# Projections and V in the order in which x and Wv arrive, own places for three residual tiles, and two expert chunks loaded later

### What is the reference?

```
x = layernorm(x + attention(x))      # 16 heads of 64, causal, D = 1024, S = 2048
logits = x @ w_router                # 8 experts, top-1
sel, wgt = argmax(softmax(logits)), its probability
for e in 8 experts:                  # F = 4096
    y = relu(x @ w1[e] + b1[e]) @ w2[e] + b2[e]
    out += (sel == e) * wgt * y
x = layernorm(x + out)
```

### What was edited?

Wv is two tensors, one for each half of the heads, and each half is loaded behind a group of x (x0, Wv half 0, x1, Wv half 1, x2, x3). Projections and V items are ordered by the groups that they read. The score pieces of a group start at fixed items (`PIECE_AT`): the first group's at item 4, with the wait for the buffers' fill that stood at item 8. GpSimd splits four projections, starts four weight casts, and splits the other four. In the second stage tiles 13, 14 and 15 get places inside the ring's chunk 3 and are loaded at the start of the stage; tiles 11 and 12 are loaded two iterations earlier. Chunks 3 and 6, which were issued at the start of the stage and behind the last scatter, are both issued once the first expert's rows have landed.

```diff
-    Wv = V(131072, BF16, 8, 1024)
+    Wv = [V(131072 + 8192 * i, BF16, 8, 512) for i in range(2)]
...
     x1t = [V(o, F32, XW) for o in (late, 180224, 65536, 69696, 73856, 114688, 118848, 123008,
-                                   163840, 168000, 172160, late, 180224, 114688, 118848, 123008)]
-    X_AFTER = {11: 0, 12: 1, 13: 5, 14: 6, 15: 7}
+                                   163840, 168000, 172160, late, 180224, 49152, 53312, 57472)]
+    X_AFTER = {11: 0, 12: 1}
...
-    ITEMS = ([("p", n) for n in range(8)] + [("v", n) for n in range(32)]
-             + [("p", n) for n in range(8, 16)])
-    ROWS0 = {14: 0, 22: 1, 34: 2}
-    NI = len(ITEMS)
+    V_ORDER = ([(tk, 0) for tk in range(8)] + [(tk, 1) for tk in range(8)]
+               + [(tk, half) for tk in range(8, 16) for half in range(2)])
+    ITEMS = [("p", 0), ("p", 1)] + [("v", n) for n in range(4)]
+    ITEMS += [("p", 2), ("p", 3)] + [("v", n) for n in range(4, 16)]
+    ITEMS += [("p", 4), ("p", 5)] + [("v", n) for n in range(16, 24)]
+    ITEMS += [("p", 6), ("p", 7)] + [("v", n) for n in range(24, 32)]
+    ITEMS += [("p", n) for n in range(8, 16)]
+
+    PIECE_AT = {}
+    for i in range(NP):
+        g = PIECES[i][0] // 4
+        lo, hi = ((4, 6), (10, 18), (22, 32), (32, 47))[g]
+        of_g = [k for k in range(NP) if PIECES[k][0] // 4 == g]
+        PIECE_AT.setdefault(lo + (hi - lo) * of_g.index(i) // len(of_g), []).append(i)
+    ROWS0 = {10: 0, 22: 1, 36: 2}
...
                 if tg == 0:
+                    gp.dma_start(bv_row, bv_h[:, :]).then_inc(s_bvl, 16)
+                if tg < 2:
+                    gp.dma_start(Wv[tg].rearrange("p a b -> p (a b)"), wv_h[tg]).then_inc(
+                        s_wvl[tg], 16)
...
-            for n in range(8):
+            for n in range(4):
+                split_heads(n)
+            for i in range(4):
+                cast_weights(i)
+            for n in range(4, 8):
                 split_heads(n)
             load_wqk(2)
-            gp.wait_ge(s_vp, 1)
-            for i in range(4):
-                cast_weights(i)
-            gp.wait_ge(s_vp, 24)
-            for i in range(4, 8):
+            for i in range(4, 7):
                 cast_weights(i)
...
             for i, (what, n) in enumerate(ITEMS):
-                if i == 8:
-                    t.wait_ge(s_init, 1)
-                if i >= 8:
-                    for k in pieces_of(i - 8):
-                        s_piece(k)
+                for k in PIECE_AT.get(i, []):
+                    if k == 0:
+                        t.wait_ge(s_init, 1)
+                    s_piece(k)
...
-            gp.wait_ge(s_x[6], 16)
-            load_w(3)
             for k in range(NTC):
                 gp.wait_ge(s_row, 3 * (k + 1))
...
                     load_w(1)
+
+            gp.wait_ge(s_xr[0], 32)
+            load_w(3)
             load_w(6)
...
-            for k in range(5, 11):
+            for k in list(range(5, 11)) + [13, 14, 15]:
                 a.dma_start(x1t[k][:, 0:1024], x_t[k]).then_inc(s_x[k], 16)
...
-                k = i + 3
+                k = i + 5
                 if k in X_AFTER:
```

More of the change, by code:

```diff
@@ L101, in build_nc @@
     wqk_h = nc.dram_tensor("wqk", [8, 128, 2048], F32, kind="ExternalInput")
-    wv_h = nc.dram_tensor("wv", [128, 8192], F32, kind="ExternalInput")
+    wv_h = nc.dram_tensor("wv", [2, 128, 4096], F32, kind="ExternalInput")
     wo_h = nc.dram_tensor("wo", [128, 8192], F32, kind="ExternalInput")
@@ L218, in build_nc @@
     s_wl = [sem("wqk_loaded0"), sem("wqk_loaded1")]
-    s_wvl, s_wol = sem("wv_loaded"), sem("wo_loaded")
+    s_wvl, s_wol = [sem("wv_loaded0"), sem("wv_loaded1")], sem("wo_loaded")
     s_pj, s_pje, s_qk = sem("proj_mm"), sem("proj_evacuated"), sem("qk_ready")
@@ L285, in _ @@
                 if tg == 0:
+                    gp.dma_start(bv_row, bv_h[:, :]).then_inc(s_bvl, 16)
+                if tg < 2:
+                    gp.dma_start(Wv[tg].rearrange("p a b -> p (a b)"), wv_h[tg]).then_inc(
+                        s_wvl[tg], 16)
+                if tg == 0:
                     gp.memset(identb[:, :], 0.0)
@@ L292, in _ @@
                     gp.memset(ones_row[:, :], 1.0).then_inc(s_const, 1)
-            gp.dma_start(bv_row, bv_h[:, :]).then_inc(s_bvl, 16)
-            gp.dma_start(Wv.rearrange("p a b -> p (a b)"), wv_h[:, :]).then_inc(s_wvl, 16)
             load_wqk(1)
@@ L324, in _ @@
                 split_heads(n)
-            ncv = 8
+            ncv = 7
             for s in range(8 * NU):
@@ L398, in v_item @@
             def v_item(n, ps):
-                tk, half = divmod(n, 2)
+                tk, half = V_ORDER[n]
                 if n == 0:
-                    t.wait_ge(s_wvl, 16)
                     t.wait_ge(s_bvl, 16)
+                if n in (0, 8):
+                    t.wait_ge(s_wvl[half], 16)
+                if half == 0 and tk % 4 == 0:
+                    t.wait_ge(s_xl[tk // 4], 16)
                 for dc in range(NDC):
                     t.matmul(ps, XT[:, tk // 4, dc, tk % 4 * 128:(tk % 4 + 1) * 128],
-                             Wv[:, dc, half * 512:(half + 1) * 512], start=(dc == 0), stop=False)
+                             Wv[half][:, dc, :], start=(dc == 0), stop=False)
                 t.matmul(ps, ones_row[:, :], bv_row[:, half * 512:(half + 1) * 512],
@@ L936, in _ @@
         def _(v):
-            for k in range(1, 11):
+            for k in list(range(1, 11)) + [13, 14, 15]:
                 v.memset(x1t[k][:, 1026:1028], 0.0)
@@ L1235 @@
         "wv": np.ascontiguousarray(
-            wv.reshape(8, 128, Dm).transpose(1, 0, 2)).reshape(128, 8192),
+            wv.reshape(8, 128, 2, 512).transpose(2, 1, 0, 3)).reshape(2, 128, 4096),
         "wo": np.ascontiguousarray(
```

### Where does the old version spend its time?

The page is one execution under the profiler, slowest core; times in us unless marked ns, Lnnn a source line. Parts: engine busy times, 40 slices in busy tenths (PEclk is TensorE's granted clock), DMA queues, the critical chain, the costliest instruction groups (busy, mean ns, idle before and its releaser), DMA issues.

```text
span 1550.7 us, 23370 instructions; the slowest of 8 cores (1532.9 to 1550.7 us)
## 1 busy us (share of the span) xinstructions
PE 1326.8 (86%) x7504; PEld 681.6 (44%) x7504; DVE 620.1 (40%) x1179; ACT 661.0 (43%) x1034; POOL 260.4 (17%) x583
## 2 busy tenths in 40 slices
PE   4799898998999888677752599999999999999995
PEld 1334444444444443223321455555464646455552
DVE  6245777777777778216642102011020303030211
ACT  1123777877777777853421221314040403131220
POOL 4103333333242331100111001001000101000100
PEclk9899999999999999989985699999999999999998
DMA  9939999999999999615397699999999999999950
GB/s 152 137 46 132 122 106 112 111 117 111 117 114 111 110 121 186 133 35 129 93 146 97 182 165 172 226 327 239 169 209 297 285 169 186 272 309 167 172 109 21
DMA packets 31337, 240.92 MB, mean 155 GB/s; under 512 B 4712, under 2 KB 4840, under 8 KB 16112
## 3 DMA queue, kind: packets, MB, share of 16 engines
q0 software_dynamic: 20688, 163.66, 70.6%
q1 hardware_dynamic: 5616, 57.31, 12.1%
q10 hardware_dynamic: 4912, 18.40, 4.5%
HBM read 365.17 MB, written 75.55 MB: 284 GB/s over the span
## 4 chain that ended last, share of the span: by engine, by line
PE 37%; DVE 4%; another core or an unknown queue 4%; DMA 4%; issue 3%; ACT 2%; DVEq 0%; ACTq 0%; POOL 0%; POOLq 0%
PE ps_all L829 19%; PE ps_all L812 13%; PE ps_all L780 3%; DMA arena<-x 2%; DVE arena L1040 1%; DMA xs<-arena 1%; DMA arena<-xs 1%; DVE arena L950 1%; PE ps_all L745 1%; DVE arena L951 1%; PE ps_all L822 1%; DVE arena L995 1%; PE ps_all L777 1%; ACT arena L907 0%
## 5 line engine op out<-in xcount | busy, mean ns | idle before, releaser
L581 DVE TENSOR_REDUCE arena<-ps_all 128x1 f32<-128x512 f32 (+1 forms) x512 | 334.9, 672 | 136.4 <-PE ps_all L418 98.7
L829 PE MATMUL ps_all<-arena 128*128 128x512 bf16 x1536 | 336.3, 382 | 0.0
L560 ACT ACTIVATE arena<-ps_all 128x1024 bf16<-128x1024 f32 x320 | 278.1, 892 | 107.6 <-PE ps_all L443 105.3
L921 ACT ACTIVATE arena<-ps_all,arena 128x320 bf16<-128x320 f32 x256 | 133.9, 527 | 438.0 <-PE ps_all L812 433.9
L812 PE MATMUL ps_all<-arena 128*128 128x320 bf16 x2048 | 284.9, 300 | 14.1 <-ACT arena L921 13.0
L812 PEld LDWEIGHTS ps_all<-arena 128*128 128x128 bf16 x2048 | 199.7, 98 | 99.1 <-issue 20.3
L418 PE MATMUL ps_all<-arena 128*128 128x512 bf16 (+3 forms) x640 | 209.8, 347 | 31.1 <-DVE arena L581 28.4
L829 PEld LDWEIGHTS ps_all<-arena 128*128 128x128 bf16 x1536 | 150.4, 98 | 185.4 <-issue 8.1
L443 PE MATMUL ps_all<-arena 128*128 128x512 bf16 (+3 forms) x640 | 173.0, 353 | 17.4 <-ACT arena L560 17.4
L393 PE MATMUL ps_all<-arena 128*128 128x512 bf16 x512 | 138.2, 384 | 38.4 <-DMA arena<-xt 21.1
L459 PE MATMUL ps_all<-arena 128*128 128x512 bf16 (+3 forms) x640 | 152.8, 355 | 0.2
(11 more groups left out here) (124 smaller groups left out, 1013.0 us busy)
## 6 DMA issues: line engine op xcount, KB each, us to landing
arena<-w POOLq DMA_DIRECT2D x40, 2048.0 KB, 28.1
wcb<-w POOLq DMA_DIRECT2D x48, 1024.0 KB, 37.1
arena<-wcb SPq DMA_DIRECT2D x24, 2048.0 KB, 24.6
arena<-xs ACTq DMA_DIRECT2D x8, 1028.0 KB, 18.1
arena<-x ACTq DMA_DIRECT2D x11, 512.0 KB, 9.4
xs<-arena SPq DMA_DIRECT2D x8, 514.0 KB, 20.0
arena<-xs ACTq DMA_DIRECT2D x8, 514.0 KB, 25.8
arena<-wqk POOLq DMA_DIRECT2D x8, 512.0 KB, 34.3
```

Of the source, the lines that this page charges most:

```text
L560: a.activation(PT[s % NPT][:, 0:w], ps_st[s % 2][:, 0:w], AF.Exp, bias=0.0, scale=1.0).then_inc(s_ex, 1)
L581: v.reduce_max(MX[gg % 2][:, j, 1 - h, p:p + 1], ps_s[n % 2][:, 0:w], AX.X).then_inc(s_sr, 1)
L829: ii = t.matmul(ps_y[q][:, half * 512:(half + 1) * 512], hT[:, fc, o:o + 128], ring8(n)[:, fc % 8, half * 512:(half + 1) * 512], start=Fal ...
L921: a.activation(hT[:, fc, :], work_f32(w)[:, 0:CAP], AF.Relu, bias=b1s[:, e, fc:fc + 1], scale=1.0).then_inc(s_wev, 1)
```

### How long did it take before?

| | before |
|---|---|
| time, median of 3 runs | 1547.92 us (1547.27 to 1580.69) |
| time of the profiled execution | 1552.25 us |
| its span, slowest core (5) | 1550.7 us |
| spans of the cores | 1532.9 to 1550.7 us |
| TensorE busy (matmul) | 1326.8 us, 86% |
| VectorE / ScalarE / GpSimd busy | 40% / 43% / 17% |
| GpSimd's DMA queue, share of 16 engines | 70.6% |

### What did the forecast say?

Two stretches were taken as bounds: the start, where TensorE waits for loads, and the way from the last residual tiles to the first expert. 1548 - 1.5 - 13 - 13 + 2.5 gave about 1523 us, range 1509 to 1537.

### What happened to the run time?

Change in run time: +0.62%.

The kernel became slower: 1557.66 us (median of 4 runs) against 1547.92 us (median of 3 runs), a ratio of 1.0062 with a 95% interval of 1.0035 to 1.009. In some executions, whatever the kernel, a part of the cores runs at a lower clock and the time is some per cent longer; such slow runs, here one of the kernel before at 1580.69 us, are left out of the comparisons. The profiled execution took 1558.49 us; its slowest core is now core 4, with 1557.1 us.

The account below looks back on a forecast made before the run.

Parts of the forecast that it names:

- Two late chunks of some 12 us each would move the queue's start by about 12 us against the first expert: Among the experts: chunks 3 and 6 now lie ahead of the second expert's chunks, costing 2 to 3 us of waits.
- a slack of 12 us: Second expert's last chunk in the kernel before: landed at 1014, needed near 1026; the forecast had this margin nearly used up.
- the strongest way to the other side: Among the experts: displaced chunks starve the first two by 25 us or more, and the kernel ends near 1550 us.
- What a late queue costs: At the second expert's last weight chunk: 2 to 3 us of waits, entered as 2.5 in the sum.
- 13 us from the tiles' own places: Between attention and experts: the last residual tile, loaded early, is added near 808 instead of holding the chain until 820.7.
- 13 us from scatter and rows without a chunk beside them: Before the first expert: last scatter falls from 17.31 to about 10 us, reading of rows from 13.61 to 7 to 8.
- The start 1 to 2 us better: At the start, where TensorE waits for loads: earlier V less waits at score pieces, entered as 1.5 us in the sum.
- 6 won by an earlier V: At the start: V could begin near 21, but steady work begins near 35 with about 8 us done; 6 won, not 14.
- two waits of 2.5: At the start: score pieces of groups 2 and 3 each wait some 2.5 us for evacuation and copies.

Follow-up runs that it names:

- the first half of the change alone: Only the new start (order of loads, projections, V and score pieces), with tiles and chunks as before, against the kernel before: 1553.47 us, ratio 1.0037.

### Why was the prediction wrong?

The prediction was 1523 us, 25 us faster; measured were 9.7 us slower (1557.66 against 1547.92). The main cause is the place of two weight chunks. Loaded only once the first expert's rows are there, chunks 3 and 6 push back everything behind them on GpSimd's DMA queue, and the stretch from the first to the last expert grows from 616 to 634 us. That eats the 15 us won ahead of it, and the new start, which loses 5 us, puts the kernel behind the old one. With nothing but the late chunks added to the old kernel it took 1555.28 us against 1547.22, with first to last expert at 634.8 us; with the whole change but these two chunks loaded by SyncE's queue from bf16 copies (half the bytes read, and another expert's weights), it took 1541.55 against 1547.57, with 616.8 us.

- *Two late chunks of some 12 us each would move the queue's start by about 12 us against the first expert, which uses up a slack of 12 us and costs 2 to 3.* This is the step that failed most. The mechanism was named, and a loss of 25 us by it was the strongest way to the other side, but its size was wrong, and no working was given for the 12. The second expert's last chunk landed 24 us later against the first expert's start in the middle of the cores (164.3 instead of 140.2 us after it), and 27 us later on core 4. The queue had been empty for 20 us near that start, so a move of less than both chunks was right, but the two chunks took 36 us there on core 4, not 24, beside the reads of other experts' rows, so that the first chunk behind them came 16.5 us later in the middle of the cores. Another 8 us came further on: beside SyncE's loads of the third expert's chunks the queue's chunks land 20 us apart instead of 12, and now three of them fell into that time instead of two. The prediction had no term for the other queues.
- *What a late queue costs.* The prediction counted only the wait for the chunk itself. That was 9.3 us on core 4. A second wait came by another road: the first expert's output rows are scattered on the same queue and had to wait behind the chunks issued ahead of them. VectorE waited 84.4 us for them on core 5 instead of 64.8, ScalarE then 6.4 us for VectorE before the second expert's norm, and TensorE 6.0 us in front of the third expert's relu (6.2 on core 4), where it had stood 1.1 us at most. Each of the two waits was followed by a slow stretch, at a granted clock of 0.52 and 0.50 over the next 4 us: 12.4 us for 48 matmuls behind the first, which took 10.5 at full clock. By the starts of the experts' first layers, the second expert took 95.4 us instead of 83.7 in the middle of the cores and the third 89.9 instead of 82.6, and behind them nothing was lost. The Trainium skill ("DMA: Bandwidth & Descriptors", Two DMAs through the same engine are not ordered) says that within one queue of one DMA engine descriptors start in order. The output rows agree: on core 4 the last of them landed 21 us behind the last chunk issued ahead of them, and 24 us behind it in the kernel before, where that chunk came 27 us earlier.
- *13 us from the tiles' own places.* Mis-sized. It was read on the slowest core of one execution, where the last residual loads held VectorE for 16.2 us; other cores showed 2 to 13, and were told of but not counted. First to last residual add fell from 119.7 to 113.4 us in the middle of the cores. With the loads left out and the chunks where they were, the time from attention to the first expert fell by only 4.6 us, and the kernel's time by nothing clear of the noise (a ratio of 0.9975 to 1.0010). Beside late chunks the own places were worth 6.4 us of that way, and the kernel took 1549.85 us with them and 1555.28 without.
- *13 us from scatter and rows without a chunk beside them.* Nearly right: last slot ready to rows read took 18.1 us instead of 28.8. It is bought by the late chunks themselves: with them alone 10.4 us were won there and 18.5 lost among the experts.
- *The start 1 to 2 us better: 6 won by an earlier V, less two waits of 2.5.* Wrong in sign, right in its parts. The three waits in front of the score pieces came as forecast (7.3, 3.0 and 3.0 us, ended by GpSimd's copies). What was left out is what follows a wait of that length: the granted clock was 0.50 in the 4 us after the first, and 0.57 and 0.66 after the two short ones. So attention began 5 us later. With the same loads and the pieces two to four items further back, it began at 145.1 us instead of 156.7, and the first half of the change alone took 1542.03 us instead of 1553.47. The small waits for VectorE, up to 0.7 us each, are not what cost: there were three in the start on core 4, and eleven in the faster kernel. How the 11.6 us split between the waits and the clock was not measured.
- *What held:* a start that is earlier by some us goes through to the end, and so does one that is later; attention kept its length (535 to 537 us in the middle of the cores) in all these kernels.

What stays open is how the 18 us split between the queue and the bytes, since the run that removed them changed both; the chunks were not tried on GpSimd's queue at a place between the last scatter and the rows, and the start with later pieces was not put together with the chunks on SyncE's queue.

### What carries over to other kernels?

When a load is moved to clear a busy place, work out anew when every later load on the same queue lands, down to the first one with slack: what the moved load takes at its new place, what other queues run beside the later ones, and what else uses that queue (here the output rows, and through them two engines). A producer's first consumer belongs as many items behind it as evacuation and copies take: an item that stands in front of a wait cost the wait and a slow clock after it. Waits differ by core (2 to 16 us here for one kind of load, and removing them gave under 7), so take the middle of the cores and not the slowest one of a single execution.

### What was not expected of the hardware?

A gap of 3 us in TensorE's work was followed by some 4 us at a granted clock of 0.57 to 0.66, so that, by an estimate from these clocks, a short wait cost nearly half as much again (1.4 to 1.7 us); removing waits of 13.3 us in all, with the slow stretches behind them, was worth 11.6 us of start. Beside SyncE's loads GpSimd's queue had 61% of the engines' time, and its 2 MB chunks landed 20 us apart instead of 12. And a scatter of 128 rows behind three 2 MB loads that had not landed yet took 59.7 us on core 4 (the middle of three), behind four 85.5 us, and 9.3 us for the second expert's rows, ahead of which none stood on GpSimd's queue.
